# Power attention: where q and k are projected, who masks, and TensorE's constant products

**Profile.** How to read it: one execution, slowest core, us unless ns; L and a number is a source line. 1 busy time by engine, 2 the same in 40 slices (tenths; PEclk the granted TensorE clock), 3 DMA queues, 4 the chain that set the end, 5 groups by cost and what they waited for, 6 DMA issues and landing times. The chain is left out here.

```text
span 603.1 us, 15659 instructions; the slowest of 8 cores (597.2 to 603.1 us)
## 1 busy us (share of the span) xinstructions
PE 512.5 (85%) x6228; PEld 356.3 (59%) x6228; DVE 433.0 (72%) x668; ACT 422.3 (70%) x743; POOL 369.0 (61%) x251
## 2 busy tenths in 40 slices
PE   3465779999999999999999999999997663888765
PEld 2223347766777676677767776677776542444433
DVE  2534788888888988888788887888894323577833
ACT  3342478888788888888888887888886641466653
POOL 0047887877688777777877876788672106266400
PEclk9756899999999999999999999999998795555577
DMA  4910001131015211142023400221111103000010
GB/s 105 311 68 0 3 23 29 41 90 53 14 50 138 62 24 32 53 141 48 16 64 78 123 24 18 59 55 20 24 29 25 21 2 98 0 1 2 2 39 9
DMA packets 30456, 30.04 MB, mean 50 GB/s; under 512 B 15408, under 2 KB 24112, under 8 KB 29616
## 3 DMA queue, kind: packets, MB, share of 16 engines
q1 hardware_dynamic: 30384, 29.05, 18.4%
HBM read 20.64 MB, written 0.13 MB: 34 GB/s over the span
## 5 line engine op out<-in xcount | busy, mean ns | idle before, releaser
L946 POOL TENSOR_TENSOR wa_qks<-wa_qkn,wa_tab_s 128x512 f32<-128x512 f32 x96 | 147.8, 1560 | 60.6 <-DVE wa_qkn L812 60.6
L952 POOL TENSOR_TENSOR wa_qkc<-wa_qkc,wa_qks 128x1024 f32<-128x1024 f32 x48 | 113.1, 2357 | 33.0 <-DVE wa_qkc L821 28.8
L806 DVE TENSOR_REDUCE wa_ssq<-wa_sq 128x16 f32<-128x1024 f32 x48 | 58.5, 1219 | 28.8 <-ACT wa_sq L684 28.0
L716 ACT ACTIVATE wa_band<-wa_probT 32x512 f32<-32x512 f32 x96 | 60.2, 627 | 8.1 <-DVE wa_probT L850 5.1
L821 DVE TENSOR_TENSOR wa_qkc<-wa_qkn,wa_tab_c 128x1024 f32<-128x1024 f32 x48 | 64.3, 1340 | 1.5
L525 PE MATMUL wa_ps_q<-st_qkv,XS 128*128 128x512 f32 x96 | 52.6, 674 | 4.6 <-DVE wa_eps L800 3.0
L525 PE MATMUL wa_ps_k<-st_qkv,XS 128*128 128x512 f32 x96 | 47.8, 620 | 8.4 <-ACT wa_kT L703 8.2
L956 POOL TENSOR_TENSOR wa_prob<-wa_prob,wa_srec 128x1024 f32<-128x1024 f32 x24 | 45.7, 1903 | 13.8 <-DVE wa_srec L841 12.9
L583 PE MATMUL wa_ps_vo<-wa_band,wa_v_sb 128*64 128x128 f32 x768 | 53.4, 282 | 0.1
L536 PE MATMUL wa_ps_vo<-st_qkv,XS 128*128 128x512 f32 x96 | 53.5, 640 | 0.0
L601 PE MATMUL wa_ps_t<-wa_o_sb,st_o 128*128 128x128 f32 x384 | 47.7, 278 | 1.4 <-ACT wa_o_sb L722 1.4
(11 more groups left out here) (192 smaller groups left out, 1108.8 us busy)
## 6 DMA issues: line engine op xcount, KB each, us to landing
st_qkv<-in_w_qkv SPq DMA_DIRECT2D x6, 1024.0 KB, 7.0
wa_band<-wa_probT SPq DMA_DIRECT2D x72, 64.0 KB, 2.0
st_qkv<-in_w_qkv SPq DMA_DIRECT2D x6, 512.0 KB, 4.6
st_o<-in_w_o SPq DMA_DIRECT2D x6, 512.0 KB, 5.0
st_up<-in_w_up SPq DMA_DIRECT2D x6, 384.0 KB, 6.7
wa_v_prev<-wa_v_sb SPq DMA_DIRECT2D x72, 32.0 KB, 1.9
st_down<-in_w_down SPq DMA_DIRECT2D x6, 192.0 KB, 6.7
wa_diag<-wa_probT SPq DMA_DIRECT2D x72, 16.0 KB, 1.9
```

The source lines that it names most:

```text
L716: act.activation(band[rows, n % 2, wd], probT[rows, n % 2, 1], ACT.Copy).then_inc(band_own, 1)
L806: dve.tensor_reduce(ssq[:, x, :], sq[:, x], AX.X, ALU.add).then_inc(ssq_done, 1)
L946: last = pool.tensor_tensor(qks[:, x, :, to], qkn[:, x, :, src], table, ALU.mult)
L952: pool.tensor_tensor(qkc[:, x], qkc[:, x], qks[:, x], ALU.add).then_inc(rotated, 1)
```

**Old kernel.**

| what | value |
|---|---|
| time, median of 3 runs (lowest to highest) | 614.83 us (603.26 to 616.25) |
| the profiled execution's own time | 604.86 us |
| its span on the slowest core (core 3) | 603.1 us |
| spans of the eight cores | 597.2 to 603.1 us |
| normalisation before power attention | about 496.1 to 512.6 us |
| power attention | about 513.0 to 583.6 us |
| busy over the span: TensorE / VectorE / ScalarE / GpSimd | 512.5 / 433.0 / 422.3 / 369.0 us |
| mean granted clock of the cores | 0.886 to 0.903 |

**Computes.**

```python
Q, K, V = split(x @ Wq.T), split(x @ Wk.T), split(x @ Wv.T)
scores = jnp.einsum('bhqd,bhkd->bhqk', Q, K) * (16.0 / Dh ** 0.5)
scores = scores - alibi_slopes[None, :, None, None] * jnp.abs(distance)[None, None]
scores = jnp.where(distance[None, None] > 0, jnp.float32(-10000.0), scores)
s = scores / (jnp.abs(scores) + 1.0)
p = ((s + 1.0) * 0.5) ** power[0]
probs = p / (p.sum(axis=-1, keepdims=True) + EPS)
out = jnp.einsum('bhqk,bhkd->bhqd', probs, V)
return merge(out) @ Wo.T
```

**Patch.**

`warm=5` puts five products of the identity, whose result nobody reads, between the transposes of the normalisation before power attention. `position(1)` moves from that block to the start of GpSimd's part of power attention. q and k get a buffer for each group and are all projected in units 0 to 2, v before the first scores; ScalarE and VectorE share the copies out of PSUM. The diagonal block is masked by GpSimd with a product by 0 or 1 (`keep`), and `masked_w` becomes a 128x256 tile whose last 64 columns hold the constant at the diagonal block's hidden entries, so that the constant products of a group are four, 64 to 256 columns wide, where they were three, 64 to 192. The values follow three units behind the scores, VectorE copies `o_raw`, and the output projection of a group follows in the slots.

```diff
                         pe.transpose(bank(ps_y, k), yT[:, tile(k)], ident[:, :]).then_inc(norm["y_turned"], 1)
+                for k in range(warm):
+                    pe.matmul(ps_q[:, 0:2 * P], ident[:, :], yT[:, 0:2 * P], start=True, stop=True, skip_group_check=True)
                 if turn:
...
@@ -991,16 +994,18 @@
-        hidden = sb("hidden", [P, QUAD, QB], I32)
+        keep = sb("keep", [P, QB])
-        qT, kT = sb("qT", [P, 2, NQ]), sb("kT", [P, 2, N])
+        qT, kT = sb("qT", [P, GROUPS, NQ]), sb("kT", [P, GROUPS, N])
-        masked_w = sb("masked_w", [P, QUAD * QB])
+        masked_w = sb("masked_w", [P, TILES * QB])
...
             pool.memset(v_pad[:, :, :, DH:DH + 1], 1.0).then_inc(padded, 1)
-            position(pool, 1)
         normalise(loads, prepare)
...
         live = lambda u: 0 <= u < UNITS
-        k_bank = lambda g: ps_p[:, :] if g else ps_d[:, :]
+        q_bank = lambda g: (ps_p[:, 0:NQ], ps_o[:, 1, 0:NQ], ps_o[:, 1, NQ:N], ps_o[:, 0, 0:NQ])[g]
+        k_bank = lambda g: (ps_d[:, :], ps_p[:, :], ps_d[:, :], ps_p[:, :])[g]
         live_group = lambda g: 0 <= g < GROUPS
...
                 def project_q(g):
-                    wait(pe, k_out, g)
-                    pe.matmul(ps_p[:, 0:NQ], wq[:, 4 * g:4 * g + 4, :].rearrange("c h d -> c (h d)"), XQ[:, :],
-                              start=True, stop=True).then_inc(q_proj, 1)
+                    if g == 3:
+                        pe.wait_ge(v_out, 1)
+                    pe.matmul(q_bank(g), wq[:, 4 * g:4 * g + 4, :].rearrange("c h d -> c (h d)"), XQ[:, :],
+                              start=(g != 2), stop=True, skip_group_check=True).then_inc(q_proj, 1)
                 def project_k(g):
-                    if g:
-                        pe.wait_ge(q_out, g + 1)
+                    if g == 1:
+                        pe.wait_ge(q_out[0], 1)
+                    if g > 1:
+                        pe.wait_ge(k_out[g - 2], 1)
                     pe.matmul(k_bank(g), wk[:, 4 * g:4 * g + 4, :].rearrange("c h d -> c (h d)"), XT[:, :],
...
                 def project_v():
-                    pe.wait_ge(k_out, 1)
                     for t in range(TILES):
-                        mm = pe.matmul(ps_d[:, P * t:P * t + P], XT[:, P * t:P * t + P], wv[:, :],
+                        mm = pe.matmul(ps_o[:, 0, P * t:P * t + P], XT[:, P * t:P * t + P], wv[:, :],
                                        start=(t == 0), stop=True, skip_group_check=True)
...
                     if kt == 0:
-                        pe.wait_ge(k_out, g + 1)
-                        pe.wait_ge(q_out, g + 1)
+                        pe.wait_ge(k_out[g], 1)
+                        pe.wait_ge(q_out[1 if g == 2 else g], 1)
                         pe.wait_ge(positioned, g + 1)
...
                             r = slice(32 * c, 32 * c + DH)
-                            mm = pe.matmul(ps_s[:, c, 0:n], kT[r, g % 2, keys], qT[r, g % 2, queries],
+                            mm = pe.matmul(ps_s[:, c, 0:n], kT[r, g, keys], qT[r, g, queries],
                                            start=False, stop=True, skip_group_check=True)
...
                         pe.wait_ge(v_out, 1)
-                        pe.wait_ge(set_up, 3)
+                        pe.wait_ge(q_out[3], 1)
+                        pe.wait_ge(set_up, 4)
+                    if u == 4:
+                        pe.wait_ge(q_out[1], 1)
                     bank = ps_o[:, g % 2, :]
                     if kt == 0:
-                        for t in range(TILES - 1, 0, -1):
-                            pe.matmul(bank[:, 0:QB * t], v_pad[:, t, 4 * g:4 * g + 4, :].rearrange("p c d -> p (c d)"),
-                                      masked_w[:, 0:QB * t], start=(t == TILES - 1), stop=True, skip_group_check=True)
+                        for t in range(TILES - 1, -1, -1):
+                            pe.matmul(bank[:, 0:QB * t + QB], v_pad[:, t, 4 * g:4 * g + 4, :].rearrange("p c d -> p (c d)"),
+                                      masked_w[:, QB * (TILES - 1 - t):], start=(t == TILES - 1), stop=True, skip_group_check=True)
                     for c in range(QUAD):
...
                 def spread_denominators(g):
...
                     wait(pe, o_out, g)
-                    pe.wait_ge(v_out, 1)
+                    if g == 0:
+                        pe.wait_ge(k_out[2], 1)
                     pe.matmul(ps_d[:, 0:NQ], row8[:, :], rd[:, :], start=True, stop=True).then_inc(spread, 1)
                 def project_out(g):
                     pe.wait_ge(o_out, g + 1)
-                    wait(pe, k_out, GROUPS)
+                    if g == 0:
+                        pe.wait_ge(k_out[3], 1)
                     pe.matmul(ps_p[:, 0:NQ], wo[:, g, :], oT[:, g, :], start=(g == 0), stop=(g == GROUPS - 1)).then_inc(projected, 1)
                 def slot(u):
...
                         score(u)
-                        if u == 0:
-                            project_v()
-                        if u % 4 == 0 and u + 4 < UNITS:
-                            project_q(u // 4 + 1)
-                        if u % 4 == 2 and u + 2 < UNITS:
-                            project_k(u // 4 + 1)
-                    if u % 4 == 2 and live_group((u - 10) // 4):
-                        spread_denominators((u - 10) // 4)
-                    if live(u - 4):
-                        values(u - 4)
-                    if u == UNITS:
-                        project_out(0)
-                    if u == UNITS + 1:
-                        project_out(1)
-                    if u == UNITS + 3:
-                        project_out(2)
+                    if u == 0:
+                        project_q(1)
+                        project_q(2)
+                        project_k(1)
+                    if u == 1:
+                        project_k(2)
+                        project_q(3)
+                    if u == 2:
+                        project_k(3)
+                    if live(u - 3):
+                        values(u - 3)
+                    if u % 4 == 1 and live_group((u - 9) // 4):
+                        spread_denominators((u - 9) // 4)
+                    if u % 4 == 3 and live_group((u - 11) // 4):
+                        project_out((u - 11) // 4)
                 project_q(0)
                 project_k(0)
+                project_v()
                 over_slots(slot)
-                project_out(GROUPS - 1)
             @block.scalar
             def _(act):
...
                 def v_copy():
...
                     act.wait_ge(padded, 2)
-                    act.activation(v_pad[:, :, :, 0:DH], ps_d[:, :].rearrange("p (t h d) -> p t h d", t=TILES, d=DH),
+                    act.activation(v_pad[:, :, :, 0:DH], ps_o[:, 0, :].rearrange("p (t h d) -> p t h d", t=TILES, d=DH),
                                    ACT.Copy).then_inc(v_out, 1)
+                def q_copies():
+                    act.wait_ge(q_proj, 3)
+                    act.activation(qT[:, 1:3, :].rearrange("p g q -> p (g q)"), ps_o[:, 1, :], ACT.Copy,
+                                   scale=16.0 / 8.0 ** 0.5).then_inc(q_out[1], 1)
+                def k_copy(g):
+                    act.wait_ge(k_proj, g + 1)
+                    act.activation(kT[:, g, :], k_bank(g), ACT.Copy).then_inc(k_out[g], 1)
                 def logs(u):
...
                 def sums_out(g):
                     act.wait_ge(capped, g + 1)
-                    wait(act, o_out, g)
                     act.activation(rd[:, :], rd[:, :], ACT.Ln).then_inc(den_ln, 1)
...
                     act.activation(rd[:, :], rd[:, :], ACT.Exp, scale=-1.0).then_inc(den_r, 1)
-                    act.activation(o_raw[:, :], ps_o[:, g % 2, 0:NQ], ACT.Copy).then_inc(o_copied, 1)
                 def slot(u):
-                    if u == 1:
-                        v_copy()
-                    if u % 4 == 1 and live_group((u - 9) // 4):
-                        sums_out((u - 9) // 4)
                     if live(u):
...
                         weights(u - 2)
+                    if u % 4 == 0 and live_group((u - 8) // 4):
+                        sums_out((u - 8) // 4)
+                k_copy(0)
                 fill()
+                v_copy()
+                q_copies()
+                k_copy(1)
                 over_slots(slot)
...
             @block.vector
             def _(dve):
-                dve.memset(cst[:, 1:2], 10000.0).then_inc(set_up, 1)
-                dve.memset(masked_w[:, :], 1.0).then_inc(zeroed, 1)
-                dve.wait_ge(loaded, LOADED)
-                dve.tensor_scalar(cst[:, 0:1], power[:, :], -float(np.log(2.0)), None, ALU.mult)
-                dve.tensor_scalar(cst[:, 3:4], power[:, :], -1.0, None, ALU.mult).then_inc(set_up, 1)
                 def q_copy(g):
                     dve.wait_ge(q_proj, g + 1)
-                    wait(dve, scored, 8 * (g - 1))
```

(70 more changed lines are left out.)

**Forecast.** The prediction took TensorE at half clock to bound power attention. Its terms, 2.9 + 3 - 5 + 5.5 - 2 + 3, near 7.5 us saved on 604.86 us, gave 597 us, range 586 to 605.

**Outcome.** The edit cost 3.4% of the run time.

The changed kernel took 623.61 us (median of 4 runs, 621.84 to 636.49), the kernel before in runs beside it 609.05 us (602.0 to 616.25). The ratio is 1.0338, with a 95% interval of 1.0316 to 1.0361: slower by 3.4%, or some 20 us. Some executions fall into a slower state, in which cores of one die take longer at a lower granted clock (here two of the four before, and the profiled one of the four after, on cores 6 and 7): the medians of this document count all executions, the ratios only the others, and what follows is read from core 3, which was not touched (621.0 us, where it took 603.1 before).

The account below looks back on a forecast made before the run.

Parts of the forecast that it names:

- the sum of the moved parts: Over power attention, gains and costs added part by part: 2.9 + 3 - 5 + 5.5 - 2 + 3, near 7.5 us saved.
- the mask taken off VectorE: In power attention, 12.0 us less on VectorE, only a quarter counted while TensorE bounds: 3 us gained.
- shorter waits at group borders: Between groups of power attention, shorter waits were to give about 3 us.
- the slower case: Power attention: clock never rises, mask behind GpSimd's subtractions delays value products (4 us), with other costs; 615 us.
- moving the position work of group 1 out of the normalisation: Before power attention, without the last two position operations the stage starts 2.9 us earlier; called certain.
- a rise in the dense early stretch: Early q, k and v projections, some 11 us dense, raise the clock for a while and halve the products: about 5.5 us.
- half clock in the middle: Middle of power attention: later groups keep scores with operands of 4 or 8 rows, so the clock returns to 0.5.
- the step that TensorE at half clock bounds the stage: Power attention, 530 to 540 us: TensorE busy 9.45 of 10 us at clock 0.50, so it sets the pace.
- Four constant products in place of three: Each group of power attention gets one more constant product, 256 columns wide: 5 us of TensorE added in all.
- ScalarE's first logarithm: Start of power attention: copies of k on ScalarE push its first logarithm back by some 2 us.

**Why the prediction was wrong.**

I predicted 597 us, faster than before, in a range of 586 to 605; it came to 623.6 us, slower by 3.4%.

**The main cause.** The change takes each unit's values three units behind its scores where the kernel before took them four behind, and puts the mask behind another unit's subtraction on GpSimd. TensorE then holds back the scores of unit v+4 for the values of v, these wait for the mask of v, and that for the subtraction of v+2 on GpSimd and for its own exponential, which stands behind the logarithms of v+2 on ScalarE; both need the scores of v+2. That is a loop through four engines of about 11 us that takes two units along. On core 3 the stage of power attention grew from 70.6 to 93.7 us with TensorE busy 58.8 and 59.0 us of it. With nothing but the values set back to four behind, the kernel took 605.12 us, 1.0023 times the time before; with the mask alone moved ahead of the subtraction 618.26 us (1.0241); with both 602.74 us (0.9956); the changed kernel stood at 1.0338. The Trainium skill, "TensorE: Matmul & The Clock Gate", section "Step-by-step: what each phase is for", says that matmuls stay in program order and that only weight loads are pulled ahead. By that rule one waiting value product stops every score behind it, and the trace agrees: for 3.95 us before the products at 562.69 TensorE runs nothing, and the scores of unit 10, whose bank VectorE had left at 559.9, begin at 564.43.

**The step that failed** is the sum of the moved parts. I counted 3 us of gain for the mask taken off VectorE, 3 us for shorter waits at group borders, for which no row stood, and in the slower case 4 us of loss for value products that wait for the mask. Each prices a part by itself. I never followed what the new order makes wait for what, nor asked what three behind in place of four does; the prediction has no term for it, and the runs put it at about 19 us. The slower case named the right wait and gave it 4 us; with the distance of three in place it cost about 19, and moving the mask alone won back about 6. That case was also tied to a clock that never rose, which did not happen. Its time of 615 us was nearer than the forecast of 597 for a reason half right.

**The start.** 2.9 us were forecast for moving the position work of group 1 out of the normalisation. The stage of the changed kernel began 4.7 us earlier on core 3: 2.9 from this and 1.8 because GpSimd's first operation, which waits for a load of positions, came at 500.64 and not at 502.48. From that operation to the stage's start all eight cores take 10.1 to 10.6 us before and 7.6 to 7.8 after; but before the change the operation itself comes at 498.8 to 502.5 by the core, so the 1.8 are luck as far as the traces show. The mechanism and the 2.9 us were right, and the loop took them back.

**The clock.** Forecast was a rise in the dense early stretch, worth 5.5 us, and half clock in the middle. The rise came: on core 3 the granted clock was 0.50 from 508 to 515 us with TensorE busy 6.73 of 7 us, then 0.82 from 515 to 522, and 0.50 from 530 to 590. On core 1 of the same execution, whose stage began 0.1 us later, it came sooner. Core 1, then core 3 (window and length, busy TensorE, its weight loads, VectorE, ScalarE, GpSimd; clock, DMA share, GB/s):

```profile
508.00:515.00 7.00, 6.60 (x33) 4.71 (x34) 2.43 (x8) 2.96 (x5) 2.94 (x3) 0.61 0.00 0
515.00:522.00 7.00, 5.33 (x41) 2.29 (x39) 6.90 (x10) 4.78 (x6) 3.09 (x2) 1.00 0.00 0
```

```profile
508.00:515.00 7.00, 6.73 (x30) 4.55 (x31) 2.21 (x7) 2.96 (x5) 2.90 (x2) 0.50 0.00 0
515.00:522.00 7.00, 6.70 (x44) 3.31 (x42) 5.40 (x10) 4.33 (x6) 1.56 (x1) 0.82 0.00 0
```

Group 0 took 18.5 us there and 20.2 on core 3, and the stage 92.5 and 93.7. So the early clock is worth something in the first group; that it is worth the 5.5 us of the forecast, no run shows, and from 522 to 530 us TensorE on core 3 stood waiting for VectorE and the mask, busy 1.77 of 8 us. With the values four behind, TensorE's busy time on core 3 fell to 51.9 us at a mean clock of 0.66 while the stage took 70.8 us. With 19 us of idle time half clock was no longer the whole bound there; the step that TensorE at half clock bounds the stage fits the kernel before better (58.8 of 70.6 us busy). The five warming products kept the clock at 0.76 against 0.53 in the normalisation and moved the time by nothing that can be measured (with the values four behind, 604.75 us without them and 605.12 with).

**The two small costs.** Four constant products in place of three take 2.61 us a group where they took 1.6 to 1.8, so 4 us of TensorE (5 forecast). ScalarE's first logarithm, for which 2 us of delay were forecast, came 10.1 us after the stage's start on core 3 and not 8.0; on the five undisturbed cores beside it, where the clock rose sooner, it came after 8.0 to 8.5 us (8.0 before). The copies of q and k that stand ahead of it wait for products, so this cost hangs on the clock and is mostly absent.

**What stays open.** With the values four behind, the stage is still some 3 us longer than before on average over the cores (71.9 against 68.7 us), and no run takes that rest apart. With the values five behind, the waits for the mask that core 3 showed are gone and the stage lasts 67.9 to 68.9 us on seven cores, about as before. VectorE then waits 21.1 us for scores and TensorE 12.5 us for VectorE to leave the score banks. That points to this hand-over as the next bound; no run changed it, so it is argued and not shown. Nor did a run put the mask back on VectorE with the values three behind.

**What to carry to other kernels.**

In a software pipeline over in-order engines, write down for each engine which unit's work stands ahead of which, and close the loops: the length of a lap divided by the units it takes along is the least time per unit, whatever the busy shares. A change of distance by one, or a mask placed behind someone else's subtraction, can cost more than all the work it saves; a ring of engines each waiting for the next, with unchanged busy time, is how it looks in a profile.

Work taken off an engine counts only where that engine ends the wait, and a clock held up counts only where TensorE does.

**What the runs showed of the hardware.**

One operation of VectorE, the scaling of `masked_w` (128x256, float32, with a scalar from a tile), took 0.34 us before the change, when GpSimd was idle. In the changed kernel it ran beside GpSimd's subtractions:

```profile
520.44 4.17 POOL L1319 TENSOR_TENSOR pa_az<-pa_az 128x1024 f32<-128x1024 f32 x2 [9.23 <-ACT pa_az L1218]
...
521.24 1.71 DVE L1309 TENSOR_SCALAR pa_masked_w<-pa_masked_w,pa_cst 128x256 f32<-128x256 f32 x1
```

It took 1.71 us, five times as long, and 1.99 us with the values four behind. The Trainium skill, "GPSIMD Engine Reference", section "8. Key points", says that GpSimd shares its SBUF interfaces with VectorE; the trace agrees for this operation, while VectorE's reads of PSUM in the same stretch kept their 0.69 us. The operation ended 0.15 us after the GpSimd subtraction that had begun before it, in both runs (at 522.95 and 522.80 us in the changed kernel, at 520.95 and 520.80 with the values four behind), so it looks like a wait for that subtraction and not like slower work.

The rise of the clock is not fixed to the program. The stage began at 508.27 us in the changed kernel and at 508.37 with the values four behind, with the same instructions up to the first scores; these ran at the lower clock in the first (0.64 us at 512.81) and faster in the second (0.42 us at 512.71), and the window from 508 to 515 us had a granted clock of 0.50 and 0.68.
